# Three reorderings in a macaron block: two sends, one root of a batch, one pair of weight copies

**Trace summary.** How to read it: one execution, slowest core, us unless ns; L and a number is a source line. 1 busy time by engine, 2 the same in 40 slices (tenths; PEclk the granted TensorE clock), 3 DMA queues, 4 the chain that set the end, 5 groups by cost and what they waited for, 6 DMA issues and landing times.

```text
span 872.2 us, 16533 instructions
## 1 busy us (share of the span) xinstructions
PE 784.7 (90%) x5457; PEld 418.7 (48%) x5457; DVE 467.6 (54%) x1748; ACT 749.1 (86%) x1028; POOL 336.1 (39%) x403
## 2 busy tenths in 40 slices
PE   4399999999899998998899999998889899999993
PEld 3378888888422222222222212322212278888882
DVE  7875522478856575236555555334533566622455
ACT  3348888876799999999999999999999977888882
POOL 2767777756502120002100002100471354777543
PEclk9999999999999999999999999999999999999998
DMA  7723433312101000000000000014011022432543
GB/s 226 177 77 90 119 101 92 123 55 70 45 8 47 1 1 2 1 1 2 1 2 1 1 1 2 1 60 134 29 56 41 26 62 62 128 97 87 161 127 103
DMA packets 65099, 52.79 MB, mean 61 GB/s; under 512 B 7846, under 2 KB 58839, under 8 KB 65008
## 3 DMA queue, kind: packets, MB, share of 16 engines
q1 hardware_dynamic: 55920, 34.73, 14.6%
q0 software_dynamic: 9088, 16.94, 6.0%
HBM read 29.56 MB, written 23.90 MB: 61 GB/s over the span
## 4 chain that ended last, share of the span: by engine, by line
PE 43%; issue 25%; ACT 18%; DVE 7%; POOL 5%; DMA 2%; ACTq 0%; POOLq 0%; SPq 0%; DVEq 0%
ACT arena L1482 17%; PE psum L1569 13%; PE psum L1590 13%; PE psum L1703 5%; PE psum L1689 2%; PE psum L1662 2%; PE psum L1540 2%; POOL sorted_x L827 2%; PE psum L1550 2%; POOL chosen_y L835 1%; POOL sq L844 1%; PE psum L1657 1%; PE psum L1615 1%; PE psum L1626 1%; POOL qh L854 1%
## 5 line engine op out<-in xcount | busy, mean ns | idle before, releaser
L1482 ACT ACTIVATE arena<-psum 128x1024 f32<-128x1024 f32 x512 | 471.7, 1124 | 4.9 <-PE psum L1689 4.8
L1703 PE MATMUL psum<-arena,V 128*16 128x512 f32 x2048 | 270.2, 599 | 2.3 <-DVE oT L1129 1.9
L827 POOL DMA_INDIRECT sorted_x<-XN,dest x128 | 125.1, 977 | 145.8 <-DVE dest L996 108.6
L1453 ACT ACTIVATE arena<-psum,arena 128x256 f32<-128x256 f32 x312 | 138.1, 473 | 27.0 <-PE psum L1569 25.8
L1569 PE MATMUL psum<-arena 128*128 128x256 f32 x624 | 150.0, 384 | 0.1
L1590 PE MATMUL psum<-arena 128*128 128x256 f32 x624 | 148.0, 380 | 0.0
L1689 PE MATMUL psum<-weights 32*128 32x512 f16 x1024 | 101.3, 385 | 41.1 <-ACT arena L1482 36.0
L835 POOL DMA_INDIRECT chosen_y<-own,y_at x108 | 105.8, 980 | 57.9 <-DVE own L1094 31.1
L1569 PEld LDWEIGHTS psum<-arena 128*128 128x128 f32 x624 | 113.7, 192 | 14.6 <-issue 1.6
L1590 PEld LDWEIGHTS psum<-arena 128*128 128x128 f32 x624 | 113.0, 190 | 13.2
L1689 PEld LDWEIGHTS psum<-weights 32*128 32x128 f16 x1024 | 26.0, 91 | 181.9 <-ACT arena L1482 168.1
(11 more groups left out here) (179 smaller groups left out, 762.7 us busy)
## 6 DMA issues: line engine op xcount, KB each, us to landing
xs<-sorted_x SPq DMA_DIRECT2D x78, 130.0 KB
weights<-in_L_ffn_W_dram SPq DMA_DIRECT2D x2, 2048.0 KB, 9.3
weights<-in_L_ffn_W_dram SPq DMA_DIRECT2D x16, 256.0 KB, 6.6
weights<-chosen_y SPq DMA_DIRECT2D x4, 1024.0 KB, 5.4
sorted_x<-zeros SPq DMA_DIRECT2D x23, 130.0 KB, 3.3
X<-in_L_attn_x_dram SPq DMA_DIRECT2D x8, 256.0 KB, 5.2
sorted_x<-XN,dest POOLq DMA_INDIRECT x128, 2.4
weights<-chosen_y SPq DMA_DIRECT2D x1, 2048.0 KB, 8.5
```

The source lines that it names most:

```text
L827: pool.indirect_dma_start(xs_dram, bass.IndirectOffsetOnAxis(ap=dest[:, k, i:i + 1], axis=0), XN[:, i, :], None).then_inc(scattered[G.g], 16)
L1453: act.activation(hid[:, N % 2, c, :], bank[c][:, 0:ST], ACT.Relu, bias=wbuf[:, N % 2, B1_AT + c:B1_AT + c + 1]).then_inc(relu_done, 1)
L1482: act.activation(probs[:, u % PSLOTS, :], psum[:, at:at + 2, :].rearrange("p b n -> p (b n)"), ACT.Exp, scale=UNSCALE).then_inc(exp_done, 1)
L1703: mm = pe.matmul(bank[6][32 * j:32 * j + VW, :], V[:, b % 2, c, 4 * g + j, :], probs[:, u % PSLOTS, j % 2 * 512:(j % 2 + 1) * 512], start= ...
```

**Old kernel.**

| | before |
|---|---|
| median of 3 runs | 872.63 us (872.24 to 873.62) |
| the profiled execution's own time, and its span | 874.08 us, 872.2 us |
| busy TensorE, ScalarE, VectorE, GpSimd | 90%, 86%, 54%, 39% |
| exponentials (L1482), 512 of them | 471.7 us, mean 1124 ns, 4.9 us idle before them |
| granted TensorE clock 226 to 229 us, 229 to 234 us, 234 to 250 us | 0.98, 0.67, 1.00 |
| an attention exponential's idle at 526.59 us | 0.24 us |
| copies of the projections' weights (L1364, L1365) | 0.56 and 0.28 us, issued at 42.35 and 42.82 us; the next one starts at 43.02 us |
| first of the 24 stores of the fourth scatter, last one | 73.72 us, 103.31 us |

**Reference program.**

```python
def moe(x):                      # E = 8 experts, top 2, hidden 512
    scores = x @ Wr + br
    w = softmax(where(top2(scores), scores, -inf))
    return sum(w[..., i:i+1] * (relu((x * ind_i) @ W1[i] + b1[i]) @ W2[i] + b2[i]) for i in range(8))

def attn(x):                     # 16 heads of 8
    q, k, v = rms_norm(x @ Wq.T, qn_w), rms_norm(x @ Wk.T, kn_w), x @ Wv.T
    return softmax(q @ k.T * 8 ** -0.5) @ v   # heads merged, then @ Wo.T

x = x + 0.5 * moe(layernorm(x))
x = x + attn(layernorm(x))
x = x + 0.5 * moe(layernorm(x))
```

**Change tried.** The last but one send of the first stage stands behind the normalisations of tiles 4 to 7 in GpSimd's list, next to the last one, which stood there already. In the second and third steps "k == 3" that prepare a whole batch (K = 11 and K = 19), the inverse root over 8 tiles, at the end of the step, becomes one over 6 tiles early in the step and one over 2 tiles at its end; `rsqrt_of(first, last)` lists the four parts of one such root, 3 operations in the first part (one of them the scaling) and 3 in each of the others. The two copies of the projections' transposed weights from PSUM stand behind the third group's places in VectorE's list instead of before that group's routing. A second branch (`general_plan`), not taken with these inputs, gets the same send.

```diff
@@ fast_plan, K == 0
-            items += [("split", 7, None), ("send", NST - 1, None), ("turn_qk", 6, 4), ("turn_qk", 7, 5)] + sum(add, []) + part[:1]
+            items += [("split", 7, None), ("send", NST - 2, None), ("send", NST - 1, None), ("turn_qk", 6, 4), ("turn_qk", 7, 5)] + sum(add, []) + part[:1]
@@ fast_plan, prep and k < 4
             if k == 3:
-                items += rsqrt_of(first, first + BT)
+                root = rsqrt_of(first, first + BT - 2)
+                items = items[:2] + root[:1] + turn_o + root[1:] + items[3:] + rsqrt_of(first + BT - 2, first + BT)
@@ general_plan
-            items += [("send", NST - 1, None)] + combines(range(BT, TILES))
+            items += [("send", NST - 2, None), ("send", NST - 1, None)] + combines(range(BT, TILES))
@@ gpsimd, stages
-                for n in range(sent, NST - 1):
+                for n in range(sent, NST - 2):
                     send(0, n)
@@ vector, constants
                 link(dve.tensor_scalar(g_scale[:, :], power[:, :], UNSCALE, None, ALU.mult))
+
+            def projections():
+
                 dve.wait_ge(w_turned, 1)
                 dve.tensor_copy(w_qkv[:, :], bank[6][:, 0:3 * D])
                 dve.tensor_copy(w_o[:, :], bank[6][:, 3 * D:4 * D]).then_inc(w_copied, 1)
@@ vector
             constants()
             aside(ROUTES, ROUTES.blocks[6], link)
+            projections()
             dve.wait_ge(bias_t, 1)
```

**Forecast.** The prediction took each part to be worth what its own stage waits for, with ScalarE the limit in attention. Sum: -1.6 - 0.9 + 0.3 = -2.2 us, from 872.6 to 870.4 us; range 869.2 to 872.3 us.

**Effect.** New time over old: 0.9975, so close to no change.

The changed kernel took 870.57 us (median; 869.63 to 871.54, 10 runs), the kernel before 872.61 us (871.44 to 873.62, 10 runs) beside it. The ratio is 0.9975, 95% interval 0.9966 to 0.9985: 2.0 us faster by the medians, 1.3 to 3.0 us by the interval.

A forecast was written before the change was run, and what follows sets the result against it.

The forecast's parts named there:

- 1.6 us from the sends: Handover to attention: ScalarE's first gap shrinks by 1.1 us and 0.5 us of the second gap's 0.9 us goes; -1.6 us.
- 0.9 us from the root: Attention: ScalarE's gaps of 0.77 and 0.24 us go with only two tiles' root left there; -0.9 us.
- 0.3 us lost by the copies: Ahead of the first expert tile: start shifts 0.7 us, the sixth tile's wait takes most of it; +0.3 us.
- the 1.1 us: Handover: normalisation of tiles 4 to 7 starts about 1.1 us sooner, ScalarE's first gap of 1.95 us shrinks by that.
- the clock's share: Handover: second gap, at granted clock 0.67 after TensorE's wait, may go with a shorter wait; 0.5 of 0.9 us taken.
- The little that was to be lost: Attention: a little lost where the six tiles' root now stands, allowed for within the root's -0.9 us.
- The feared case: Fourth scatters, 0.7 us later, gate the fourteenth expert tile; handover stays as long, only the roots' 0.3 us gained: 873.0 us.

**Why the prediction was right.**

The change gained 2.0 us (872.61 to 870.57 us, ratio 0.9975, 0.9966 to 0.9985), and the forecast was 2.2 us, from three terms: 1.6 us from the sends, 0.9 us from the root, 0.3 us lost by the copies. The cause of the gain is that ScalarE, which limits attention, waits less at two places, and the traces give each its size. From the first to the 409th of the 512 exponentials of attention it took 379.73 us with neither place changed, 378.66 us with the sends moved, 378.30 us with the root in two pieces and 377.24 us with both, all at a granted clock of 1.00 at the handover: 1.07 us for the sends and 1.43 us for the root. (ScalarE's idle time fell from 4.9 to 1.9 us in the first pair of traces, but there the clock had fallen in the one of before.) The mechanisms of all three parts were right. The sizes of two were not, and that the sum came so close is in part luck: with the clock at 1.00 the sends were put 0.5 us too high and the root 0.5 us too low.

**The sends: the place and the 1.1 us were right, the clock's share was a guess.** The forecast was that the first normalisation of the second half of a batch, which stood behind two stores of about 1.28 us each on GpSimd (one send), would start when its root ends, 1.1 us sooner, and take as much from ScalarE's gap. It started 1.03 us sooner, counted from the first exponential, with GpSimd now waiting 1.52 us for the root, and in runs with the granted clock at 1.00 the gap went from 1.42 to 0.34 us. The Trainium skill, in "TensorE: Matmul & The Clock Gate", section "Architectural detail: the array is 16× 32×32, not 1× 128×128", calls GpSimd's queue strictly first in, first out for each of its Q7 cores. The traces agree: the normalisation came at 225.55 us, right behind the store of 224.58 us, though what it needed was there 1.2 us before. The other term, 0.5 us from the second gap, read one execution as the rule. The second gap is 0.36 us in all seven traces in which the clock stayed, with the sends moved or not, so nothing is gained there; in the profiled execution of before the clock fell to 0.67, the two gaps were 1.95 and 0.90 us, and attention took 0.9 us more than with the clock at 1.00 and the same order at the handover. With the sends alone the kernel took 871.63 us where the kernel before took 873.32 us, ratio 0.9984, a gain of 1.4 us (0.6 to 2.2). That holds 1.08 us, and the forecast's 1.6 us as well. How much of it is the clock stays open. The mean granted clock of a run was 0.993 or less in 20 of 65 runs in which the sends stood as before and in 3 of 43 in which they were moved, which fits a fall that the shorter wait prevents. But a mean doesn't say where the clock fell, and such runs weren't slower: of 27 runs of the kernel before on one chip, the 7 at 0.993 had a median of 872.84 us and the other 20 one of 873.45 us. That the shorter wait prevents the fall is not shown.

**The root: the place right, the size too small.** The forecast was that the root over eight tiles holds VectorE, so that the evacuation which TensorE's values need comes late, and that the gaps of 0.77 and 0.24 us would go, for 0.9 us. They went: 344 exponentials in a row without a gap of note. VectorE does 24 more instructions (4.3 us more busy, 467.6 to 471.9) and attention still takes 1.43 us less. The forecast counted a gap as its idle time. But an exponential takes 1.12 us and one starts every 0.90 us while ScalarE has work, so a gap also costs the overlap of 0.22 us, and two that close altogether give 1.44 us. The little that was to be lost where the six tiles' root now stands was not seen in the sum. With the root alone the kernel took 871.56 us where the kernel before took 873.32 us, ratio 0.9983, 1.5 us (0.7 to 2.3).

**The copies: the mechanism right, the 0.3 us not excluded and not shown.** The forecast was that the third group's places come no sooner (they came at 52.09 us, 51.93 before), that the first expert tile starts 0.7 us later (0.61, and 0.72 us with the copies alone), and that the sixth tile's wait for its rows takes most of that. The forecast put that wait at up to 0.72 us, which is the idle time of the weight loads; TensorE's matmuls waited 0.49 us. With the copies alone the sixth tile came 0.28 us later and the kernel took 873.39 us against 873.32 us (ratio 1.0005, 0.9995 to 1.0016, so from 0.4 us gained to 1.4 us lost). With the sends and the root changed and the copies left at their old place, 5 runs had the lowest median of all, 869.72 us, ratio 0.9965 (0.9952 to 0.9979) against 0.9975 and 0.9973 for the whole change. That is 0.9 and 0.7 us better, with intervals that overlap: the copies may cost more than 0.3 us, and no run shows that they gain. The copies made four times over cost 1.4 us more by the medians; the first expert tile came 2.17 us later and the sixth 1.18 us, with its wait of 1.02 us gone. So it is that wait that makes one pair cheap, and not a place off the path. The feared case, in which the later fourth scatter gates the fourteenth tile, didn't come: between the sixth and the fourteenth tile's transposes lie 31.4 to 32.0 us in every trace, also where the fourth scatter started at 76.78 us and not at 73.72 us.

**What in the traces was not the change.** The first trace of after has its first exponential 1.2 us sooner than that of before, which looks like a gain of the moved copies, because the first expert tile's matmuls ran at full rate (1.89 us for eight, not 3.38). It is not: with only the root changed, so with the first stage as before, the first exponential came as early, at 221.46 us. Two chances met here. The sixth tile waits for its rows in both traces (0.49 us before, 0.66 us after), and it came 0.71 us sooner as the third scatter's last store landed 2.77 us from issue and not 3.55 us; for the same program it took 2.77 us in one execution and 4.34 us in another. The faster matmuls freed TensorE in time for these rows: with the copies moved and the slower ones it was free for that tile only at 78.91 us, against 77.92 us. Over eight traces the eight matmuls took 1.89 us in four and 3.26 to 3.51 us in four: one of the four with the copies moved and three of the four with them at their old place were fast, and the same program, profiled twice, showed both. Eight traces are too few to say whether the copies' place shifts the odds. The Trainium skill, in "TensorE: Matmul & The Clock Gate", section "What you observe", says that the point at which matmuls get fast varies from run to run, by half a microsecond either way. The traces agree that it varies, with 1.89 and 3.26 us for one program; by more than that, as in the fast execution two transposes at 56.91 us were already quicker (0.45 us, not 0.63) and in the other the matmuls from 59.43 us were still slow.

**What to carry to other kernels.**

Ask of each gap of the limiting engine what the engine that ends it was doing, and whether that needed to come first: one entry moved behind another in a strictly ordered list, or one long chain cut in two around an evacuation, was worth 1.07 and 1.43 us here. Price a gap of an engine whose instructions overlap at its idle time plus the overlap that is lost (0.22 us here), if it closes altogether. A delay ahead of a tile that waits for its data anyway is cheap only up to that wait (0.49 to 1.20 us in the six traces that had one here). And where the forecast is under 0.3%, look at two executions of the same kernel before a difference between two traces is called an effect: here the same program's first exponential lay at 221.52 and at 223.73 us, while the time between two points inside the changed stage repeated to 0.03 us.

**What the runs showed of the hardware.**

- The granted clock of a stretch was 1.00 while eight 128 x 256 matmuls in float32 took 3.76 to 3.78 us in seven traces, and the first eight of the first expert tile 3.26 to 3.51 us in four, where later ones took 1.89 us: early in this kernel it is the durations that show TensorE's half rate (1.2 GHz against 2.4 GHz), not that record.
- At the handover a stretch in which TensorE was busy 1.30 of 3 us came ahead of a fall of the granted clock to 0.67 over 5 us; with the same order of work at the handover and 1.47 of 3 us (only the root changed) or 1.27 of 3 us (only the copies moved) the record stayed at 1.00. So the clock falls there in some executions and not in others.
- The last store of one scatter of 128 rows landed 2.77, 3.55 and 4.34 us after its issue in three executions, and the tile behind it started at 77.92, 78.63 and 79.87 us.
- An exponential over 128 x 1024 took 1.12 us, and one started every 0.90 us while ScalarE had work (six in 5.62 us).
